# A macaron block (feed-forward, attention, feed-forward) with another order of work: gate rounds, engines and PSUM banks rearranged

## Chip, cores and metric

One Trainium2 chip, all 8 cores, one launch. Each core takes 4 of the 32 sequences and runs the same program on them; the cores don't talk to each other. The metric is the device time of the slowest core in microseconds.

## What is computed

Per sequence (256 tokens of width 128), with all weights shared:

```python
x = x + 0.5 * ffn(layernorm(x))
x = x + attention(layernorm(x))
x = x + 0.5 * ffn(layernorm(x))        # the same ffn weights again
# ffn(x) = mole2(relu(mole1(x))); a mole layer, 128 -> 512 -> 128:
gates = softmax(x @ R)                              # per token, 3 experts
out   = x @ W + b + (1/8) * sum_e gates[e] * ((x @ A[e]) @ B[e])   # rank 8
# attention: 16 heads, q and k of 16, v of 8; phi = 2nd-order Taylor feature map
A = tril(phi(q) @ phi(k).T)                         # equals (1 + s + s*s/2), s = q.k / 4
y = (A @ v) / (phi(q) . cumsum(phi(k)) + 1e-12);    out = y @ Wo
```

## The kernel before

The program is five streams written out by hand, one per engine (`@block.tensor`, `.vector`, `.scalar`, `.gpsimd`, `.sync`), each a list of calls with explicit waits on semaphores in front of them. An engine works its list in order; a wait holds back all that is behind it. The calls are small methods of `FeedForward` (one object `ff1`, one `ff2`) and `Attention` (`att`), with the sequence number 0 to 3 as argument. Nothing loops: the three layers of the four sequences are interleaved in each list. Names that matter:

- **Norms** (lines 82 to 119). `stats` and `mean_var` on VectorE; `rstd` on GpSimd (a power, L113), or `rstd_and_shift` (L116, L119), which also makes the shift that a norm on ScalarE needs. `norm` itself (two instructions of 128x128) is on VectorE (L94) or ScalarE (L104).
- **Feed-forward.** `xT` transposes on TensorE, `xT_hi` (ScalarE) and `xT_lo` (VectorE) split the result into two 16-bit parts. `hidden_hi`, `hidden_lo`, `adapters1` make the hidden layer in PSUM in two halves; `h_hi` (ScalarE, L278) and `h_lo` (VectorE, L252) split it; `second_hi`, `second_lo`, `adapters2` are layer two; `residual` adds to x on VectorE, or `y_out` on ScalarE (L281) and `residual` on GpSimd (L293) do.
- **Gate rounds.** The softmax gates of a layer and sequence are item (layer, sequence). Items are done in rounds of one or two: `logits` (L217, L221), `exps` (ScalarE, L272), `gates` (L230 to L245), then `zsT` transposes on TensorE (L325) and one copy per item by ScalarE (L275) or VectorE (L248). `adapters1` and `adapters2` need these.
- **Attention.** `project_hi/lo`, `qk_hi` (ScalarE, L483), `qk_lo` (VectorE, L436), `hi_again` (a second copy of the high part, 128x512 16-bit, L440 VectorE or L486 ScalarE), `stack` (8 transposes on TensorE, L562, and a copy of 128x1024, L443 VectorE or L489 ScalarE). Then per sequence 8 `scores` (TensorE), 8 `square` (ScalarE, L500, 128x768 each), 8 `mask` (GpSimd, L518), 4 `head_sums`, `sums`, `ytok`, `normalise`, `yT`, `output`, `residual` (L468).

PSUM has 8 banks, given by tables; `scores` takes two neighbouring ones. What is reused next in a bank has to wait for its readers. `warm_up` issues matmuls on zeros, whose result nobody reads.

Of the kernel before, what the change touches and what calls it, by code (L numbers as in the profile page):

```python
# [7 lines left out]
ALU = mybir.AluOpType  # L8
ACT = mybir.ActivationFunctionType
# [44 lines left out]
class Norm:  # L54


    def __init__(self, nc, ctx, name, mem):
# [15 lines left out]
        self.xn_act = sem("xn_act")  # L73

# [35 lines left out]
    def gpsimd(self, e, ops):  # L110
# [12 lines left out]
        ops.rstd, ops.rstd_and_shift = rstd, rstd_and_shift  # L123
# [244 lines left out]
class Attention(Norm):  # L368


    def __init__(self, nc, ctx, name, mem, banks):
# [10 lines left out]
        self.hi_again_act = sem("hi_again_act")  # L382
        self.stack_ps = sem("stack_ps")
# [128 lines left out]
    def gpsimd(self, e):  # L512
# [8 lines left out]
        ops.mask = mask  # L521
# [96 lines left out]
def program(nc, x, first, stack1, second, stack2, attention, out):  # L618
    with ExitStack() as ctx:
# [5 lines left out]
        def sem(name):  # L625
# [20 lines left out]
            for w in (m.awh, m.awl))  # L646
# [55 lines left out]
        def _(sp):  # L702
# [26 lines left out]
        def _(pool):  # L729
# [9 lines left out]
            for k in range(3):  # L739
                for layer in range(2):  # L740
# [8 lines left out]
            f1.rstd(0)  # L749
# [24 lines left out]
            pool.wait_ge(att.squares, 3)  # L774
# [12 lines left out]
            a.mask(0, 6)  # L787
            pool.wait_ge(att.squares, 8)
# [4 lines left out]
            a.mask(1, 1)  # L793
            pool.wait_ge(att.squares, 11)
# [12 lines left out]
            a.mask(2, 0)  # L807
            pool.wait_ge(att.squares, 18)
# [1042 lines left out]
```

## Time and profile before

| | us |
|---|---|
| median of 3 runs (lowest, highest) | 99.26 (99.22, 99.53) |
| the profiled execution | 100.08 |
| its slowest core, first to last instruction | 98.4 |
| busy: TensorE, VectorE, ScalarE, GpSimd | 87.3, 76.5, 66.5, 35.7 |

The profiled execution is one run, and its page shows core 5, the slowest. Between its span and its time lie 1.7 us of starting and ending. Matmul busy time counts each instruction to the end of its pipeline, so a TensorE that is busy all the time can still have room: its matmuls overlap.

### The profile page before, as it was taken

Reading aid. Unit: us, or ns where it says so; the run is one execution under the profiler, and the core shown is the slowest. Engines: PE = TensorE matmul, PEld = TensorE weight load, DVE = VectorE, ACT = ScalarE, POOL = GpSimd, SP = SyncE. Lnnn points to the kernel's source line nnn. Section 1 sums busy time; section 2 is a strip of 40 time slices with the busy share of each in tenths; the row PEclk is TensorE's granted clock in tenths of the full one; section 3 lists DMA queues with packets and bytes.
Section 4 is the critical chain, followed back from the end, with each engine's and each line's share of the span. In section 5 each row is a group of like instructions: output and inputs, shape, how many; then the busy total and the mean of one; then the engine's idle time right before and its main releaser. Section 6 shows DMA issues by size and latency. Waiting matters only on the chain.

```text
span 98.4 us, 2776 instructions; the slowest of 8 cores (96.6 to 98.4 us)
## 1 busy us (share of the span) xinstructions
PE 87.3 (89%) x1117; PEld 64.9 (66%) x1117; DVE 76.5 (78%) x269; ACT 66.5 (68%) x130; POOL 35.7 (36%) x74
## 2 busy tenths in 40 slices
PE   4979839989989989899999999999999999999550
PEld 1336628977588775656688567666568997799420
DVE  4359989479959999996868426988978997986971
ACT  6943597522768799979989989899971423565230
POOL 4502370400402005787523773379950202000220
PEclk9999996699999999999999999999999999999998
DMA  2798000000000000000000000000000000000014
GB/s 62 111 280 260 1 3 7 0 0 0 0 0 13 0 0 0 7 0 0 0 7 0 0 7 0 0 10 0 0 7 0 0 7 0 0 0 0 7 54 160
DMA packets 1965, 2.46 MB, mean 25 GB/s; under 512 B 224, under 2 KB 1600, under 8 KB 1952
## 3 DMA queue, kind: packets, MB, share of 16 engines
q1 hardware_dynamic: 1952, 2.28, 8.2%
q8 instruction: 9, 0.15, 0.6%
q14 instruction: 4, 0.03, 0.1%
HBM read 1.76 MB, written 0.52 MB: 23 GB/s over the span
## 4 chain that ended last, share of the span: by engine, by line
PE 50%; DVE 30%; ACT 6%; DMA 5%; POOL 3%; issue 2%; SPq 1%
PE ps L528 26%; PE ps L302 14%; PE ps L562 6%; DMA first_in<-first 5%; DVE ff_hl L252 4%; DVE qk L436 2%; DVE att_bn L82 2%; DVE x_sb L257 2%; DVE ff_zs_sb L245 2%; PE ps L532 2%; DVE att_xn_sb L94 1%; PE ps L325 1%; PE ps L597 1%; DVE q_stack L443 1%; DVE k_stack L443 1%
## 5 line engine op out<-in xcount | busy, mean ns | idle before, releaser
L500 ACT ACTIVATE G<-ps 128x768 f32<-128x768 f32 x32 | 24.3, 823 | 1.1 <-PE ps L528 1.0
L518 POOL TENSOR_SCALAR_AFFINE_SELECT G<-G 128x512 f32<-128x512 f32 x32 | 20.2, 643 | 12.0 <-ACT G L500 11.5
L528 PE MATMUL ps<-G,vf 128*32 128x256 f32 (+1 forms) x256 | 12.9, 330 | 0.0
L278 ACT ACTIVATE ff_hh<-ps 128x512 f16<-128x512 f32 x16 | 8.9, 593 | 4.4 <-PE ps L302 4.3
L302 PE MATMUL ps<-w2h,ff_hh 128*128 128x155 f16 x64 | 11.3, 246 | 0.0
L252 DVE SCALAR_TENSOR_TENSOR ff_hl<-ps,ff_hh 128x512 f16<-128x512 f32 x16 | 10.5, 683 | 1.0 <-ACT ff_hh L278 0.9
L302 PE MATMUL ps<-w2l,ff_hh 128*128 128x155 f16 x64 | 11.2, 246 | 0.0
L528 PEld LDWEIGHTS ps<-G,vf 128*32 128x32 f32 x256 | 6.9, 109 | 4.6 <-issue 1.0
L562 PE MATMUL ps<-ident,qk 128*128 128x128 f16 x128 | 8.8, 220 | 0.3 <-ACT G L500 0.3
L293 POOL TENSOR_TENSOR x_sb<-x_sb,ff_y_sb 128x256 f32<-128x256 f32 x3 | 2.2, 723 | 19.0 <-ACT ff_y_sb L281 19.0
L528 PE MATMUL ps<-q_stack,k_stack 64*128 64x128 f16 (+1 forms) x128 | 8.7, 246 | 0.2
L302 PE MATMUL ps<-ff_xh,w1h 128*128 128x256 f16 x32 | 7.8, 273 | 0.8 <-DVE w1l L857 0.7
L562 PEld LDWEIGHTS ps<-ident,qk 128*128 128x128 f16 x128 | 7.4, 98 | 1.5 <-issue 0.8
L113 POOL TENSOR_TENSOR ff_rs<-ff_ve,neg_half 128x2 f32<-128x2 f32 x6 | 4.1, 695 | 10.7 <-DVE ff_ve L90 10.7
L272 ACT ACTIVATE ff_ex<-ff_lg 128x12 f32<-128x12 f32 (+1 forms) x9 | 1.9, 212 | 8.8 <-DVE ff_lg L221 8.6
L302 PE MATMUL ps<-ff_xh,w1l 128*128 128x256 f16 x32 | 7.8, 272 | 0.0
L1390 PE MATMUL ps<-warm 128*128 128x512 f16 (+1 forms) x21 | 6.7, 452 | 1.2 <-DVE warm L859 1.2
L302 PE MATMUL ps<-w2h,ff_hl 128*128 128x155 f16 x64 | 7.2, 238 | 0.0
L325 PE MATMUL ps<-ident,ff_zs_sb 128*96 128x128 f16 x32 | 4.0, 226 | 3.6 <-DVE ff_zs_sb L245 3.6
L302 PEld LDWEIGHTS ps<-w2h,ff_hh 128*128 128x128 f16 x64 | 6.7, 105 | 0.4 <-ACT ff_hh L278 0.2
L302 PEld LDWEIGHTS ps<-w2l,ff_hh 128*128 128x128 f16 x64 | 6.7, 105 | 0.1
L528 PEld LDWEIGHTS ps<-q_stack,k_stack 64*128 64x128 f16 x128 | 4.0, 94 | 3.9 <-issue 1.9
(130 smaller groups left out, 219.3 us busy)
## 6 DMA issues: line engine op xcount, KB each, us to landing
x_sb<-x SPq DMA_DIRECT2D x4, 128.0 KB, 3.5
out_x<-x_sb SPq DMA_DIRECT2D x4, 128.0 KB, 1.8
aw_in<-attention SPq DMA_DIRECT2D x1, 384.0 KB, 5.4
second_in<-second SPq DMA_DIRECT2D x1, 310.0 KB, 5.0
stack_in<-stack SPq DMA_DIRECT2D x1, 192.0 KB, 4.7
first_in<-first SPq DMA_DIRECT2D x1, 141.5 KB, 4.7
first_in<-first SPq DMA_DIRECT2D x1, 128.0 KB, 4.7
stack_in<-stack SPq DMA_DIRECT2D x1, 48.0 KB, 5.0
```

What stands on the lines that cost most here:

```text
L82: last = e.bn_stats(self.bn[:, s, t, :], self.x_tile(s, t))
L113: e.tensor_tensor(self.rs[:, s, :], self.ve[:, s, :], self.m.neg_half[:, :], ALU.pow).then_inc(self.rstd, 1)
L252: e.scalar_tensor_tensor(out=self.hl[:, s, cs, :], in0=self.hidden_bank(s, k), scalar=0.0, in1=self.hh[:, s, cs, :], op0=ALU.max, op1=ALU. ...
L278: e.activation(self.hh[:, s, 2 * k:2 * k + 2, :], self.hidden_bank(s, k), ACT.Relu).then_inc(self.h_hi, 1)
L293: e.tensor_tensor(xs, xs, self.y_sb[:, s, :], ALU.add).then_inc(self.done_pool, 1)
L302: return e.matmul(out, lhsT, rhs, start=start, stop=stop, skip_group_check=True)
L325: last = e.transpose(self.zsT_bank(layer, s)[:, t * P:(t + 1) * P], self.zs_sb[:, r, i, t, :, :].rearrange("p k c -> p (k c)"), m.ident16[ ...
L500: e.activation(m.G[:, k, :, 0:SW], self.score_banks(b, k), ACT.Square, bias=1.0, scale=0.25 / (WS * WS)).then_inc(self.squares, 1)
L518: e.affine_select(out=g, in_=g, compare_op=ALU.is_ge, fill=0.0, base=0, pattern=[[0, SP], [1, P]], channel_multiplier=-1).then_inc(self.ma ...
L528: return e.matmul(out, lhsT, rhs, start=start, stop=stop, skip_group_check=True, **kw)
L562: last = e.transpose(self.stack_bank(b, which, half)[:, n, t * P:(t + 1) * P], rows, m.ident16[:, :])
L1390: pe.matmul(m.ps[:, 7, 0:columns], warm[:, 0:P], warm[:, 0:columns], start=True, stop=True, skip_group_check=True)
```

## The change

Counts of each kind of work stay the same; who does it, in which order, and in which banks, changes. The second feed-forward's gate rounds become (1,0) | (1,1) | (2,0)+(1,2) | (2,1)+(1,3) | (2,2)+(2,3), from (1,0)+(1,1) | (2,0)+(1,2) | (1,3) | (2,2)+(2,1) | (2,3). By engine:

- **norm**: VectorE 9, ScalarE 3, GpSimd 0 become VectorE 5, ScalarE 3, GpSimd 4 (ff1 2 and 3, att 1, ff2 3).
- **hi_again**: VectorE 6, ScalarE 2 become VectorE 5, ScalarE 1, GpSimd 2.
- **residuals of the feed-forwards by way of ScalarE and GpSimd**: three (ff1 3, ff2 0 and 1) become one (ff1 1); VectorE gets two more.
- **stack copies**: ScalarE 5, VectorE 11 become 4 and 12. **sums**: ScalarE 4, VectorE 4 become 3 and 5. **zsT copies**: ScalarE 10, VectorE 6 become 11 and 5.
- All bank tables and all five orders are new. Warm-up matmuls in ff1 stand elsewhere, and ten more stand before the last gate round's transposes.

```diff
+        def norm(s):                       # Norm.gpsimd
+            for t in range(ST):
+                last = e.tensor_scalar(self.xn_sb[:, s, t, :], self.x_tile(s, t), self.mv[:, s, t, 0:1],
+                                       self.rs[:, s, t:t + 1], ALU.subtract, ALU.mult)
+            last.then_inc(self.xn_pool, 1)
+        def hi_again(b, which):            # Attention.gpsimd
+            e.tensor_copy(m.qk[:, :, which, :, 2 - which, :], m.qk[:, :, which, :, 0, :]).then_inc(self.hi_again_pool, 1)
...
-        ff2 = FeedForward(nc, ctx, "ff2", m, [[(1, 0), (1, 1)], [(2, 0), (1, 2)], [(1, 3)], [(2, 2), (2, 1)], [(2, 3)]], {
+        ff2 = FeedForward(nc, ctx, "ff2", m, [[(1, 0)], [(1, 1)], [(2, 0), (1, 2)], [(2, 1), (1, 3)], [(2, 2), (2, 3)]], {
...
 @block.gpsimd
+            pool.wait_ge(att.qk_hi, 2)
+            a.hi_again(0, 1)
+            pool.wait_ge(att.rstd, 2)
+            a.norm(1)
             pool.wait_ge(att.squares, 1)
             a.mask(0, 0)
             pool.wait_ge(att.squares, 2)
             a.mask(0, 1)
-            pool.wait_ge(att.squares, 3)
+            pool.wait_ge(att.qk_hi, 3)
+            a.hi_again(1, 0)
             a.mask(0, 2)
...
             a.mask(3, 1)
+            pool.wait_ge(ff2.variance, 2)
+            f2.rstd_and_shift(1)
             pool.wait_ge(att.squares, 27)
             a.mask(3, 2)
...
 @block.scalar, from the second feed-forward half of ff1 to the first square
-            f1.h_hi(3, 0)
-            f1.h_hi(3, 1)
-            a.v_hi(0); a.v_full(0); a.qk_hi(0, 0); a.hi_again(0, 0); a.qk_hi(0, 1); a.hi_again(0, 1)
-            a.xT_hi(1); f1.exps(3); a.v_hi(1); a.stack(0, 0, 1); a.stack(0, 1, 0); f1.zsT(2, 3)
-            a.qk_hi(1, 0); f1.y_out(3); a.square(0, 0)
+            f1.y_out(1); f1.h_hi(3, 0); a.xT_hi(0); f1.h_hi(3, 1)
+            a.qk_hi(0, 0); a.qk_hi(0, 1); a.v_hi(0); a.v_full(0)
+            a.stack(0, 0, 0); a.stack(0, 0, 1); a.xT_hi(1); a.square(0, 0)
...
 @block.tensor, the same stretch (waits left out)
-            f1.adapters1(3, 0); f1.adapters1(3, 1); a.v(0); f1.second_lo(2, 1)
-            f1.second_hi(3, 0); a.project_hi/lo(0, 0); f1.second_lo(3, 0); a.project_hi/lo(0, 1)
-            f1.second_hi(3, 1); f1.second_lo(3, 1); a.xT(1); a.stack(0, 0, 0); a.stack(0, 0, 1)
-            a.v(1); a.stack(0, 1, 0); a.stack(0, 1, 1); f1.zsT(2, 2); f1.adapters2(2); f1.zsT(2, 3)
-            a.project_hi/lo(1, 0); f1.adapters2(3); a.scores(0, 0)
+            a.xT(0); f1.second_hi(2, 1); a.project_hi/lo(0, 0); a.project_hi/lo(0, 1); f1.second_lo(2, 1)
+            a.v(0); f1.second_hi(3, 0); a.stack(0, 0, 0); a.stack(0, 0, 1); a.stack(0, 1, 0)
+            f1.second_lo(3, 0); a.xT(1); f1.second_hi(3, 1); a.scores(0, 0)
+            f1.second_lo(3, 1); a.scores(0, 1); a.scores(0, 2); a.stack(0, 1, 1); a.project_hi/lo(1, 0)
...
 @block.tensor, the end
             f2.second_lo(3, 1)
-            f2.zsT(2, 1); f2.zsT(2, 2); f2.adapters2(1); f2.adapters2(2); f2.zsT(2, 3); f2.adapters2(3)
+            warm_up(10, 1)
+            f2.zsT(2, 2); f2.zsT(2, 3); f2.adapters2(2); f2.adapters2(3)
```

In the three stretches of ScalarE and TensorE above calls are put on one line each, and their waits are left out. At the start VectorE now makes `stats(1)` and the two small router weights before it norms sequence 1, and ScalarE norms sequence 0; GpSimd norms ff1's 2 and 3. The f2 norm of sequence 1 and 2 is on ScalarE, that of 1 between the squares (3,5) and (3,6). In TensorE's list `f2.hidden_hi(0, 0)`, `f2.z1` and `f2.hidden_lo(0, 0)` stand before `head_sums(3, 1)`; before the change no hidden matmul stood ahead of `head_sums(3, 3)`.

## Rows read from the trace of the kernel before

**Rows 1.** The cores: span and mean granted TensorE clock.

```profile
core 1: 97.1 us, clock 0.990
core 5: 98.4 us, clock 0.978
```

**Rows 2.** Stages of core 5: length, busy time (instructions) of PE, PEld, DVE, ACT, POOL; PEclk.

```profile
15.40:18.80 3.40, 3.40 (x28) 3.19 (x26) 2.77 (x9) 1.95 (x5) 1.20 (x3) 0.52 0.03 5
18.80:37.80 19.00, 17.42 (x211) 14.01 (x210) 15.86 (x61) 12.33 (x29) 1.91 (x4) 1.00 0.01 2
37.80:72.80 35.00, 34.36 (x555) 23.56 (x554) 27.09 (x74) 32.47 (x55) 22.85 (x36) 1.00 0.01 2
72.80:92.10 19.30, 19.05 (x249) 16.76 (x245) 16.55 (x68) 8.37 (x22) 2.01 (x3) 1.00 0.01 3
```

**Rows 3.** Timeline of core 1: last gate instruction of two rounds, first square.

```profile
12.79 0.26 DVE L245 TENSOR_TENSOR ff_zs_sb<-ff_zg,ff_zs_sb 128x96 f16<-128x96 f32 x1
20.46 0.26 DVE L245 TENSOR_TENSOR ff_zs_sb<-ff_zg,ff_zs_sb 128x96 f16<-128x96 f32 x1
36.60 0.82 ACT L500 ACTIVATE G<-ps 128x768 f32<-128x768 f32 x1
```

**Rows 4.** Timeline of core 5: start, gate rounds, adapters, a pair of `h_lo`, squares.

```profile
9.19 0.74 DVE L857 SCALAR_TENSOR_TENSOR b1s<-stack_in,row_scale,b1s 32x512 f16<-32x512 f32 x1
12.94 0.26 DVE L245 TENSOR_TENSOR ff_zs_sb<-ff_zg,ff_zs_sb 128x96 f16<-128x96 f32 x1
14.47 0.61 PE L302 MATMUL ps<-ff_zsT,b1s 96*128 96x256 f16 x4 [0.51 <-ACT ff_zsT L275]
21.70 0.26 DVE L245 TENSOR_TENSOR ff_zs_sb<-ff_zg,ff_zs_sb 128x96 f16<-128x96 f32 x1
25.71 0.26 DVE L245 TENSOR_TENSOR ff_zs_sb<-ff_zg,ff_zs_sb 128x96 f16<-128x96 f32 x1
29.89 1.28 DVE L252 SCALAR_TENSOR_TENSOR ff_hl<-ps,ff_hh 128x512 f16<-128x512 f32 x2
37.84 0.82 ACT L500 ACTIVATE G<-ps 128x768 f32<-128x768 f32 x1
63.63 7.28 ACT L500 ACTIVATE G<-ps 128x768 f32<-128x768 f32 x10
72.04 0.80 ACT L500 ACTIVATE G<-ps 128x768 f32<-128x768 f32 x1
```

**Rows 5.** Groups of equal shape: busy, mean ns; idle before them, what ended it.

```profile
L500 ACT ACTIVATE G<-ps 128x768 f32<-128x768 f32 x32 | 24.3, 823 | 1.1 <-PE ps L528 1.0
L489 ACT ACTIVATE q_stack<-ps 128x1024 f16<-128x1024 f16 x3 | 3.1, 1041 | 0.0
L483 ACT ACTIVATE qk<-ps 128x512 f16<-128x512 f32 x8 | 4.7, 603 | 0.4 <-PE ps L528 0.4
L104 ACT ACTIVATE ff_xn_sb<-x_sb,ff_nmr,ff_rs 128x128 f32<-128x128 f32 x4 | 1.8, 486 | 1.4 <-POOL ff_nmr L119 1.4
L518 POOL TENSOR_SCALAR_AFFINE_SELECT G<-G 128x512 f32<-128x512 f32 x32 | 20.2, 643 | 12.0 <-ACT G L500 11.5
L756 POOL MEMSET ones_tri<- 128x256 f16 x1 | 0.6, 627 | 0.0
L758 POOL TENSOR_SCALAR_AFFINE_SELECT ones_tri<-ones_tri 128x256 f16<-128x256 f16 x1 | 0.8, 783 | 0.1
L736 POOL TENSOR_SCALAR_AFFINE_SELECT ident<-ident 128x128 f32<-128x128 f32 x1 | 0.3, 297 | 0.2 <-POOL row_scale L734 0.2
```

**Rows 6.** Timeline of core 5: GpSimd and VectorE side by side near the end.

```profile
92.28 0.72 POOL L293 TENSOR_TENSOR x_sb<-x_sb,ff_y_sb 128x256 f32<-128x256 f32 x1 [10.08 <-ACT ff_y_sb L281]
92.31 0.81 DVE L245 TENSOR_TENSOR ff_zs_sb<-ff_zg,ff_zs_sb 128x96 f16<-128x96 f32 x1
```

**Rows 7.** Timeline of core 5: last matmuls of layer two, last residual.

```profile
91.62 0.44 PE L302 MATMUL ps<-w2h,ff_hl 128*128 128x155 f16 x4
95.79 0.42 DVE L257 SCALAR_TENSOR_TENSOR x_sb<-ps,x_sb 128x256 f32<-128x256 f32 x1 [0.38 <-PE ps L302]
```

More of the change, by code:

```diff
@@ L929, in _ @@
             a.stats(0)
-            dve.wait_ge(ff1.z2_ps, 2)
-            f1.logits(2)
             dve.wait_ge(att.stats, 1)
             a.mean_var(0)
-            dve.wait_ge(ff1.exps, 3)
-            f1.gates(2)
             dve.wait_ge(ff1.h_hi, 5)
             f1.h_lo(2, 0)
+            dve.wait_ge(att.rstd, 1)
+            a.norm(0)
             dve.wait_ge(ff1.h_hi, 6)
@@ L985, in _ @@
             a.stack(1, 0, 0)
+            dve.wait_ge(att.stack_ps, 6)
+            a.stack(1, 0, 1)
+            dve.wait_ge(ff1.y_ps, 3)
+            f1.residual(2)
+            dve.wait_ge(ff1.done, 2)
+            a.stats(2)
             dve.wait_ge(att.stats, 3)
@@ L989, in _ @@
             a.stack(1, 1, 0)
-            dve.wait_ge(ff1.done_pool, 1)
+            dve.wait_ge(att.stack_ps, 8)
+            a.stack(1, 1, 1)
+            dve.wait_ge(att.rstd, 3)
+            a.norm(2)
+            dve.wait_ge(ff1.y_ps, 4)
+            f1.residual(3)
+            dve.wait_ge(ff1.done, 3)
             a.stats(3)
@@ L1054, in _ @@
             f2.mean_var(1)
-            a.stack(3, 1, 1)
-            dve.wait_ge(att.sums_ps, 12)
-            a.sums(2, 1)
-            dve.wait_ge(ff2.rstd, 1)
-            f2.norm(0)
-            dve.wait_ge(ff2.rstd, 2)
-            f2.norm(1)
             dve.wait_ge(att.ytok_ps, 3)
@@ L1507, in _ @@
+            pe.wait_ge(ff1.h_lo, 7)
+            a.v(0)
+            f1.second_hi(3, 0, opens=True)
+            pe.wait_ge(att.hi_again, 1)
+            a.stack(0, 0, 0)
+            a.stack(0, 0, 1)
+            pe.wait_ge(att.hi_again_pool, 1)
+            pe.wait_ge(att.qk_lo, 2)
+            a.stack(0, 1, 0)
+            f1.second_lo(3, 0)
+            pe.wait_ge(ff1.h_lo, 8)
+            pe.wait_ge(att.xn_pool, 1)
+            a.xT(1)
             f1.second_hi(3, 1)
-            pe.wait_ge(ff1.h_lo, 8)
+            pe.wait_ge(att.stack_dve, 1)
@@ L1683, in _ @@
-            pe.wait_ge(att.squares, 30)
-            pe.wait_ge(ff2.xn, 2)
-            f2.xT(1)
-            a.scores(3, 7)
             pe.wait_ge(att.y, 3)
             a.yT(2)
+            pe.wait_ge(att.squares, 29)
+            a.scores(3, 6)
+            pe.wait_ge(att.squares, 30)
+            a.scores(3, 7)
+            pe.wait_ge(ff2.xT_hi, 1)
+            f2.hidden_hi(0, 0)
+            pe.wait_ge(ff2.xT_lo, 1)
+            f2.z1_hi(0, True)
+            f2.z1_lo(0)
+            f2.hidden_lo(0, 0)
@@ L1734, in _ @@
+            f2.hidden_lo(2, 0)
             pe.wait_ge(ff2.h_lo, 2)
             f2.second_lo(0, 1)
-            pe.wait_ge(att.done, 4)
-            f2.hidden_hi(1, 1)
-            f2.hidden_hi(2, 0)
-            f2.hidden_lo(1, 1)
-            f2.hidden_lo(2, 0)
-            f2.zsT(1, 1)
-            pe.wait_ge(ff2.xn, 4)
+            pe.wait_ge(ff2.h_hi, 3)
+            f2.second_hi(1, 0, opens=True)
+            f2.hidden_hi(2, 1)
+            pe.wait_ge(ff2.h_lo, 3)
+            f2.second_lo(1, 0)
```

1003 lines of the change are left out of this document (485 added, 518 removed), and 8 rows, old and new, of the table att.

## The prediction, made before the changed kernel was run

> **What bounds the kernel now.** I read the cores first [rows 1]. Core 5 sets this execution, with a mean clock of 0.978 against core 1's 0.990; the stages [rows 2] show why: from 15.4 to 18.8 us the clock was 0.52, that is near 1.2 GHz in place of 2.4 GHz, behind two idle stretches of TensorE (the adapter matmuls at 14.47 waited for gates that ended at 13.20) [rows 4]. Core 1 lay 0.15 us ahead of core 5 at the end of the first gate round and 1.24 ahead at the end of the second (12.79 and 12.94, 20.46 and 21.70), and still 1.24 at the first square (36.60, 37.84) [rows 3, 4]. So the slow clock cost core 5 1.1 us, once; everything behind it runs the same on both cores. Without it core 5 would span 97.3.
>
> Next the stages. From 37.8 to 72.8 ScalarE is busy for 32.47 of 35.00 us [rows 2]. TensorE shows 34.36, but with 24 of weight loads and overlapping pipelines: it has room. This stage runs at the pace of the 32 squares, 24.3 us of ScalarE [rows 5], and of the copies between them. From 72.8 to 92.1 TensorE is full (19.05 of 19.30) and ScalarE is busy for only 8.37. From 18.8 to 37.8, before the first square, TensorE is busy for 17.42 of 19.00, VectorE 15.86, ScalarE only 12.33 [rows 2]. That is the loss: the engine that bounds the next 35 us idles, since TensorE first finishes the whole first feed-forward. Then comes the tail, from the last layer-two matmuls at 91.62 to the end at 98.4 [rows 7].
>
> So I cost: when the first square starts, how long the stretch of squares is, what TensorE has left behind it, and the tail. I walked the new lists by hand, each step with its duration in the trace; times are for core 5 without the slow clock (first square at 37.84 - 1.1 = 36.75).
>
> **The start.** ScalarE norms sequence 0 (2 x 0.49) [rows 5] and VectorE goes straight to sequence 1 and the router weights; both z1 are in PSUM by about 9.0 us. `logits(0)` starts near 9.2, `stats`, `mean_var` of 2 and `stats` of 3 stand between it and `gates(0)`, which ends near 12.4 instead of 13.2; then the adapter stack's low part (0.74 [rows 4]) and the copy (0.3): adapters at 13.5 instead of 14.47, 1.0 us earlier. VectorE still has the low parts of the attention and second weights to make (0.96 + 0.80), so `second_hi(0,0)` starts near 15.25, hardly earlier than before, but TensorE has by then done 0.6 us more of its hidden matmuls.
>
> **From there to the first square.** VectorE in order: moments of 3, `xT_lo(2)`, four `h_lo` at 0.6 (two took 1.28) to 18.5, `logits(1)`, `xT_lo(3)`, `gates(1)` (1.35) to 20.65, about as before (21.70 + 0.26 - 1.1). Then `logits(2)` and `gates(2)` follow directly to 22.95; before, that round ended at 25.71 + 0.26 - 1.1 = 24.9 [rows 4]. From there: residual 0, stats, moments, rstd (0.7) and norm of att 0 to 25.7; transposes and xT_hi to 26.6; projections of q and k at once, `qk_hi(0,0)` at 27.65, `qk_hi(0,1)` to 28.9; `qk_lo` and the copy on VectorE to 30.2; `stack(0,0,*)` and `stack(0,1,0)` to 30.9; `second_lo(3,0)`, `xT(1)`, `second_hi(3,1)` to 32.0; scores, and the first square at 32.5. That is 4.2 us earlier. What was moved behind it are `second_lo(3,1)`, `v(1)`, the projections of sequence 1, the last stack and the last gate round of ff1 with adapters: TensorE work that now lies beside squares, where it has room.
>
> GpSimd is on this path twice: `hi_again(0,1)` and `norm(1)` of attention stand one behind the other, and `stack(0,1,0)` and `xT(1)` wait for them. The trace has neither operation on GpSimd. For the copy of 128x512 in 16 bits the nearest rows are 0.643 (128x512, 32-bit, one input) and twice the 0.627 or 0.783 of 128x256 in 16 bits, 1.25 or 1.57 [rows 5]. The walk above used 0.85; I take 1.25, nearest in type. Half a norm is 128x128 in 32 bits: 0.297 from the select of that shape, at most 0.72 (two inputs, 128x256) [rows 5, 6]; I take 0.42. The copy adds 0.4 at 1.25 and 0.7 at 1.57; the norm adds up to 0.6. I put the first square at 33.0, 3.7 us earlier (range 3.0 to 4.2).
>
> **The stretch of squares.** Before: 34.2 us from the first to the last square's start [rows 4], ten of them back to back taking 7.28, so 0.72 each, the rest copies and 2.5 us idle. After, ScalarE has between them one `qk_hi` (0.50, its mean of 0.60 less the overlap of 0.1 that the squares show) more, one `stack` (0.93) less, a `hi_again` (0.53), one 256-wide copy (0.28), a norm of two instructions (0.8) and an `exps` (0.1) more: +1.3 us. New idle: before (0,6) and (0,7) about 0.5 while VectorE makes stacks, about 0.4 around each of (1,4), (1,7) and (2,2), where all `head_sums` of sequence 1 and its sums stand ahead in TensorE's list, and the norm and transposes of ff2 before (3,6). I count 3.0 in place of 2.5. The stretch becomes 36.0, +1.8. `hi_again(1,0)` on GpSimd in front of `mask(0,2)` delays two masks by up to 0.6; `head_sums(0,1)`, who waits for them, is then 0.3 late. I add 0.2.
>
> **Behind the squares.** TensorE sets the pace. `hidden_hi(0,0)`, `z1(0)` and `hidden_lo(0,0)` are already done: six matmuls of 256 columns at 0.11 (four took 0.61 with the last one's pipeline) [rows 4] and the small ones, -0.8. Against it, `rstd_and_shift(1)` (1.3) stands before `mask(3,2)` and waits for VectorE until about 64.8, so the last four masks run 0.6 behind and `head_sums(3,3)` waits some 0.7 for the last, where before it waited little. The rounds of ff2 leave waits of 0.1 to 0.3 at `gates(2)` and `gates(3)`, about what it had before. Together -0.4 (range -0.8 to +0.4).
>
> **The tail.** The last round is now double and starts only when both y banks are complete, while before it was single but VectorE reached it 1 us late, behind the round before, in which one instruction took 0.81 instead of 0.26 beside a GpSimd residual [rows 6]. After `second_lo(3,1)`: logits, exps, gates 2.1, transposes and copy 0.7, adapters 0.4, two residuals 0.85: 4.1, against 95.79 + 0.42 - 92.06 = 4.15 [rows 7]. No gain, 0.1 lost if residuals 0 and 1 hold VectorE. The ten warm-up matmuls (about 1.1 us) fit in the 2.1 in which TensorE waits.
>
> **Sum**: -3.7 + 1.8 + 0.2 - 0.4 = -2.1 us; a path walked meets fewer collisions than the chip, but it has also no credit for the four norms and the copy that VectorE sheds (some 2 us, in stages where it was 83 to 87% busy), so I leave it: -2.2. The profiled execution took 100.08 for a span of 98.4, 1.7 on top; the median of 99.26 fits a slowest core of 97.6, one without the slow clock. So 99.26 - 2.2 = **97.1 us**; for this case alone 95.8 to 98.4.
>
> A rule of the Trainium skill speaks against the moves to GpSimd. What the row shows: an instruction of VectorE with two SBUF inputs took 0.55 us longer beside 0.72 us of GpSimd [rows 6], that is 0.76 us lost per us of GpSimd. "GPSIMD Engine Reference", Key points, says that GpSimd shares its SBUF interfaces with VectorE and contends with instructions in a two-port mode or with two SBUF inputs; the trace agrees. The change adds eight norm halves and two copies (3.4 + 2.5) and drops two residuals (1.4): 4.5 us more. With a third of VectorE's time in such instructions that is 4.5 x 0.76 / 3 = 1.1 us; if all of it lay on the path, 98.2.
>
> **Rivals.**
> *The slow clock comes back.* For it: TensorE still idles about 0.6 and 0.6 us at 11.7 to 13.4, and one of eight cores fell with idle stretches of 1.3 and 0.5. Against: the stretches are shorter. As the slowest core counts, it costs 1.1: 98.2 us. Chance 0.14.
> *The stretch of squares takes it all.* The earlier first square is worth nothing if TensorE, in order and with deferred work between the scores, lets ScalarE wait. Each sequence would need 0.5 us more idle than I count. For it: VectorE is busy for 27.09 of these 35 us and ScalarE for 32.47 [rows 2], so a late copy is not caught up. Against: in the walk TensorE catches up. 99.2 us. Chance 0.12.
> *GpSimd's queue becomes the bound* (slower than before). Masks, copies, norms and powers stand in one list; its added work is 4.5 us at my prices, 7.3 at the high ends. Prices at the upper bounds cost 0.7 + 0.6 on the way to the first square and 0.6 at the masks; the stretched VectorE instructions 1.1. It loses once all this passes 2.2, with the masks late by more than ScalarE's lead: above 1.6 us per copy or 0.8 per norm half. Then about 3.0 more: 100.1 us. Chance 0.14. It is not likelier, since GpSimd was busy for 22.85 of 35.00 us [rows 2].
>
> **How the numbers follow.** Forecast 0.60 (97.1), slow clock 0.14 (98.2), no gain 0.12 (99.2), GpSimd 0.14 (100.1). 0.3%, about what a measurement can tell from no change, is 0.3 us. Faster: 0.60 + 0.14 + 0.03 = 0.77; within: 0.07; slower: 0.14 + 0.02 = 0.16. The range takes in the first three cases and the early end of the forecast: 95.5 to 99.6.
>
> **What would show it.** First square near 33 us in the trace of after (36.6 to 37.8 before) and last near 69; TensorE busy less than 16 us of the stretch behind `head_sums(3,3)`. GpSimd's copy near 1.25 and norm half near 0.4. `zs` of ff1's rounds near 12.4, 20.6 and 23. Wrong if the idle time of ScalarE between squares is above 4 us, if masks end more than 1 us behind their squares in a row, or if the clock falls in any stage where TensorE is full.

## The result, and the profile after

The changed kernel takes 99.28 us (median of 20 runs) against 99.51 for the kernel before (20 runs beside it): a ratio of 0.997 with a 95% interval of 0.9956 to 0.9984, 0.3% faster where 2.2% was forecast. The ratio is taken without the few runs in which some cores ran at a lower clock. Its profiled execution took 99.13 us, with core 7 the slowest.

The cores of after, to be read against [rows 1]:

```profile
core 1: 97.0 us, clock 0.986
core 6: 96.6 us, clock 0.990
core 7: 97.4 us, clock 0.987
```

The timeline of after on core 7, at the places of [rows 3, 4, 6, 7]:

```profile
11.28 2.23 POOL L126 TENSOR_SCALAR ff_xn_sb<-x_sb,ff_mv,ff_rs 128x128 f32<-128x128 f32 x2
11.76 0.31 DVE L252 TENSOR_TENSOR ff_zs_sb<-ff_zg,ff_zs_sb 128x96 f16<-128x96 f32 x1
13.95 0.60 PE L309 MATMUL ps<-ff_zsT,b1s 96*128 96x256 f16 x4
20.31 0.26 DVE L252 TENSOR_TENSOR ff_zs_sb<-ff_zg,ff_zs_sb 128x96 f16<-128x96 f32 x1
22.65 0.26 DVE L252 TENSOR_TENSOR ff_zs_sb<-ff_zg,ff_zs_sb 128x96 f16<-128x96 f32 x1
29.73 0.62 POOL L530 COPY qk<-qk 128x512 f16<-128x512 f16 x1
30.33 1.58 POOL L126 TENSOR_SCALAR att_xn_sb<-x_sb,att_mv,att_rs 128x128 f32<-128x128 f32 x2
33.32 0.81 ACT L508 ACTIVATE G<-ps 128x768 f32<-128x768 f32 x1 [0.44 <-PE ps L539]
...
70.92 1.53 ACT L508 ACTIVATE G<-ps 128x768 f32<-128x768 f32 x2
90.63 0.44 PE L309 MATMUL ps<-w2h,ff_hl 128*128 128x155 f16 x4
93.02 0.26 DVE L252 TENSOR_TENSOR ff_zs_sb<-ff_zg,ff_zs_sb 128x96 f16<-128x96 f32 x1
94.35 0.76 DVE L264 SCALAR_TENSOR_TENSOR x_sb<-ps,x_sb 128x256 f32<-128x256 f32 x2 [0.38 <-PE ps L309]
```

The first square starts at 33.32, where core 1 of before had 36.60 and core 5, with its slow clock, 37.84. The last starts at 71.61: the second of the two at 70.92, by the windows below. So the 3.3 us are gained (3.6 between the kernels' median cores, 36.5 and 32.9), and lost again before the last square. The stretch between the two takes 34.20 to 34.22 us on every core of before and 38.28 to 38.30 on every core of after, so one profiled execution of each is enough to place the loss.

The windows of before, core 5, between the starts of the squares (0,0), (1,0), (1,4), (2,0), (3,0) and the last, then the whole (columns as in [rows 2]):

```profile
37.84:46.83 8.99, 8.53 (x132) 5.70 (x130) 7.91 (x25) 8.37 (x14) 7.16 (x11) 1.00 0.01 2
46.83:52.97 6.14, 6.14 (x98) 4.68 (x90) 4.87 (x11) 5.67 (x11) 2.66 (x4) 1.00 0.01 3
52.97:56.62 3.65, 3.64 (x66) 2.39 (x62) 2.05 (x5) 3.41 (x6) 2.07 (x4) 1.00 0.00 0
56.62:65.69 9.07, 8.94 (x154) 6.37 (x150) 6.10 (x18) 8.19 (x14) 4.75 (x8) 1.00 0.01 3
65.69:72.04 6.35, 6.30 (x100) 3.89 (x104) 5.69 (x16) 6.02 (x11) 6.21 (x11) 1.00 0.01 3
37.84:72.04 34.20, 33.56 (x534) 23.03 (x536) 26.62 (x73) 31.67 (x53) 22.85 (x36) 1.00 0.01 2
```

The same of after, core 7:

```profile
33.32:43.66 10.34, 9.82 (x150) 6.44 (x149) 8.03 (x27) 8.66 (x14) 5.97 (x10) 1.00 0.01 2
43.66:50.01 6.35, 6.13 (x72) 4.22 (x72) 5.71 (x17) 5.86 (x14) 3.63 (x6) 1.00 0.01 3
50.01:56.95 6.94, 6.94 (x127) 4.95 (x124) 6.47 (x15) 5.52 (x9) 2.54 (x4) 1.00 0.01 2
56.95:65.17 8.22, 8.05 (x140) 5.82 (x136) 5.99 (x18) 7.54 (x12) 5.38 (x9) 1.00 0.01 3
65.17:71.61 6.44, 6.44 (x104) 4.24 (x104) 4.39 (x16) 6.29 (x11) 5.14 (x10) 1.00 0.00 0
33.32:71.61 38.29, 37.38 (x580) 25.66 (x583) 30.58 (x89) 33.87 (x57) 22.66 (x37) 1.00 0.01 2
```

The last lines hold the argument. The stretch grew by 4.1 us. So did TensorE's busy time (33.56 to 37.38, 46 matmuls and transposes more) and VectorE's (26.62 to 30.58); ScalarE's grew by 2.2. TensorE is busy 98% of the stretch in both kernels, but each matmul is counted to the end of its pipeline, so this share does not say how much more work it could take. I call the five sections 1 to 5. In section 1 1.35 us are lost, in section 2 0.2, in section 3, where 127 TensorE instructions stand in place of 66, 3.3; in section 4 0.85 come back, and section 5 loses 0.1.

### The profile page after: what moved, and what is told of

The parts are those of the page before. It is cut to its first block, busy times and chain, and to the rows that moved or that the text cites. A ratio compares the mean times of both kernels' runs of the same rounds, so it can differ in the third digit from the quotient of the medians.

```text
span 97.4 us, 2801 instructions; the slowest of 8 cores (96.6 to 97.4 us)
## 1 busy us (share of the span) xinstructions
PE 86.9 (89%) x1129; PEld 64.3 (66%) x1129; DVE 76.3 (78%) x263; ACT 65.4 (67%) x126; POOL 42.0 (43%) x82
## 4 chain that ended last, share of the span: by engine, by line
PE 48%; DVE 21%; POOL 10%; DMA 6%; ACT 5%; issue 3%; SPq 3%; POOLq 1%; DVEq 0%
PE ps L539 23%; PE ps L309 15%; DMA x_sb<-x 6%; PE ps L573 5%; DVE att_xn_sb L95 3%; POOL ff_xn_sb L126 3%; POOL att_rs L114 3%; ACT G L508 2%; PE ps L313 2%; POOL att_xn_sb L126 2%; DVE x_sb L264 2%; DVE att_bn L83 1%; POOL ff_rs L114 1%; DVE ff_zs_sb L252 1%; DVE ff_hl L259 1%
## 5 line engine op out<-in xcount | busy, mean ns | idle before, releaser
L1397 PE MATMUL ps<-warm 128*128 128x256 f16 (+1 forms) x33 | 9.0, 402 | 1.2 <-DVE warm L876 1.2
L309 PE MATMUL ps<-w2h,ff_hh 128*128 128x155 f16 x64 | 10.1, 231 | 0.0
L309 PE MATMUL ps<-w2l,ff_hh 128*128 128x155 f16 x64 | 10.1, 232 | 0.0
L114 POOL TENSOR_TENSOR ff_rs<-ff_ve,neg_half 128x2 f32<-128x2 f32 x5 | 3.5, 700 | 10.7 <-DVE ff_ve L91 10.7
L282 ACT ACTIVATE ff_zsT<-ps 96x256 f16<-96x256 f16 x11 | 4.0, 377 | 4.8 <-PE ps L332 4.8
L114 POOL TENSOR_TENSOR att_rs<-att_ve,neg_half 128x2 f32<-128x2 f32 x4 | 2.9, 718 | 9.2 <-DVE att_ve L91 9.1
L309 PE MATMUL ps<-w2h,ff_hl 128*128 128x155 f16 x64 | 6.7, 232 | 0.0
L1397 PEld LDWEIGHTS ps<-warm 128*128 128x128 f16 x33 | 3.7, 117 | 4.4 <-issue 2.7
```

The lines of the kernel that those rows point to most:

```text
L114: e.tensor_tensor(self.rs[:, s, :], self.ve[:, s, :], self.m.neg_half[:, :], ALU.pow).then_inc(self.rstd, 1)
L282: e.activation(self.zsT[layer - 1][:, s, :], self.zsT_bank(layer, s), ACT.Copy).then_inc(self.zsT_act, 1)
L309: return e.matmul(out, lhsT, rhs, start=start, stop=stop, skip_group_check=True)
L1397: pe.matmul(m.ps[:, bank, 0:columns], warm[:, 0:P], warm[:, 0:columns], start=True, stop=True, skip_group_check=True)
```

## The experiments

Every kernel below is after, with one edit, unless it says before. "Stretch" is first to last square start, on core 0; it repeats within 0.03 us between cores. An "image" in the recorded texts is a sequence, and each theory (T1 to T10) is told in the text where it first appears. The stage behind it runs to the start of the last residual: 23.07 us in after, 95.79 - 72.04 = 23.75 in before [rows 4, 7]. Total ratios are to the kernel before.

**One engine made lighter at a time.** First GpSimd, TensorE (in both kernels) and ScalarE.

```diff
 # e1: mask
-g = ...[:, 0:2 * SP:2, :];    pattern=[[0, SP], [1, P]]
+g = ...[:, 0:2 * SP:2, 0:16]; pattern=[[0, SP], [1, 16]]
 # e2 (after), e3 (before): project_hi
-mm(out, m.axh[:, b % 2, tok], m.wqkl[:, cols], False, False)
+if b == 0:
+    mm(out, m.axh[:, b % 2, tok], m.wqkl[:, cols], False, False)
 # e4: @block.scalar
-a.hi_again(1, 1)            # now on GpSimd behind mask(0, 2)
-f2.norm(1)                  # now on VectorE ahead of yT_lo(2)
```

> The kernel after, but every mask on GpSimd clears only 16 of the 128 columns of its diagonal blocks, so part of the masking is left out and GpSimd loses most of its work between the first and the last square (38.3 us in the trace of after, 34.2 before). Theory T1 (TensorE, in order, is the second bound of that stretch: 2.8 us of TensorE work was moved into it): the masks were not what the chain waited for, the stretch stays within 0.4 us of 38.3 and the total within 0.5 us. Rival T2 (GpSimd: its queue, or its work beside VectorE's normalisations, which took 0.90 to 1.27 us beside masks against 0.60 us alone): VectorE's normalisations in the stretch fall to about 0.6 us each and the stretch falls by 1.0 to 2.0 us. Rival T3 (ScalarE's own contents, 33.9 us against 31.7): no change.

> The kernel after without the products of the low parts of the q and k weights for images 1 to 3: 12 matmuls of 256 columns, about 1.3 us of TensorE work (0.107 us each), are left out, all between the first and the last square; no other engine has less to do. T1 (TensorE is a bound there): the stretch of 38.3 us falls by 0.8 to 1.3 us, the total by as much. T2 (GpSimd) and T3 (ScalarE's contents): under 0.3 us.

> The same 12 matmuls left out of the kernel before, whose stretch of squares took 34.2 us with 2.5 us of ScalarE idle and 29.5 us of TensorE work. T1: here TensorE has 4.7 us to spare, so that the stretch falls by less than in the kernel after, 0 to 0.5 us. T2 and T3: under 0.3 us in both kernels. If both kernels lose 1 us, the moved work is not what set them apart.

> The kernel after with two pieces of ScalarE's work in the stretch given away: the second copy of k of image 1 (0.62 us) goes to GpSimd, the second feed-forward's normalisation of image 1 (two halves, 0.77 us) to VectorE; nothing is left out. T3 (ScalarE's contents set the stretch): it falls by 1.1 to 1.4 us. T1: ScalarE only idles longer in the first half, where TensorE comes late, so the stretch falls by 0 to 0.6 us, from the second half, where the squares do stand back to back. T2: GpSimd has one copy more, so the stretch grows by up to 0.5 us.

Measured:

- e1: 37.42 us, 0.86 less (section 1 by 0.31, section 2 by 0.56; total ratio 0.989). That lies between what T1 allowed (0.4) and what T2 asked for (1.0 to 2.0).
- e2: 38.07, 0.21 less, all of it in section 1. T1 in its first form, that TensorE's work counts one to one, fell: 1.3 us of it were worth 0.2.
- e3: 34.09, 0.12 less. Ten of the twelve products lie in the stretch of before (524 TensorE instructions in place of 534).
- e4: 37.51, 0.77 less, all in section 5, where the norm left ScalarE. That is more than T1's 0.6 and less than T3's 1.1. The copy that left ScalarE in section 1 changed nothing. The edit also spared GpSimd the shift that a norm on ScalarE needs. The last square came earlier because the norm no longer stood ahead of it in ScalarE's list, but the stage behind the squares became 1.8 us longer, so the total rose (1.007): the end mark of the stretch moved, and nothing was won.

In e1 VectorE's norms beside the masks fell as T2 said:

```profile
42.58 0.60 DVE L95 TENSOR_SCALAR att_xn_sb<-x_sb,att_mv,att_rs 128x128 f32<-128x128 f32 x2 [0.45 <-POOL att_rs L114]
45.62 0.64 DVE L95 TENSOR_SCALAR att_xn_sb<-x_sb,att_mv,att_rs 128x128 f32<-128x128 f32 x2
```

In after the same pairs take longer:

```profile
43.53 0.90 DVE L95 TENSOR_SCALAR att_xn_sb<-x_sb,att_mv,att_rs 128x128 f32<-128x128 f32 x2 [0.82 <-POOL att_rs L114]
46.71 1.27 DVE L95 TENSOR_SCALAR att_xn_sb<-x_sb,att_mv,att_rs 128x128 f32<-128x128 f32 x2 [0.45 <-POOL att_rs L114]
```

Yet 11.3 us less of GpSimd bought only 0.86 us, and sections 3 to 5 did not move.

**Two at once, and the order.**

```diff
 # e5: e1 and e2 together
 # e6: @block.gpsimd
+pool.wait_ge(att.variance, 3); a.rstd(2)     # from behind a.mask(0, 6)
 a.mask(0, 6)
 # e7: @block.tensor; in @block.scalar square(1, 4) and square(1, 5) move up likewise
 a.ytok(0)
+a.scores(1, 4)                               # from behind a.yT(0)
 a.project_hi/lo(2, 0); a.project_hi/lo(2, 1)
+a.scores(1, 5)                               # from behind a.project_lo(3, 1)
 ...
 a.head_sums(1, 2)
+a.scores(2, 0)                               # banks 4, 5; from behind a.head_sums(1, 3)
 # e8: ff1.norm(2), ff1.norm(3), att.norm(1), ff2.norm(3), att.hi_again(0, 1), (1, 0):
 #     from @block.gpsimd to @block.vector
```

> Both omissions at once in the kernel after: masks of 16 instead of 128 columns (alone: stretch of squares 38.28 to 37.42 us) and the 12 products of the low parts of the q and k weights of images 1 to 3 (alone: 38.28 to 38.07 us). Theory T4 (two chains end together: TensorE's own order, and the one over GpSimd's masks and reciprocal roots and VectorE's normalisations of images 2 and 3; taking from one alone gives only the little by which it leads): together they give clearly more than the sum of 1.07 us, 1.5 to 2.2 us, so a stretch of 36.1 to 36.8 us. Rival T5 (neither matters beyond what each showed, the rest is the order in which ScalarE takes its instructions): no more than the sum, a stretch of 37.2 us or more.

> The kernel after with one swap in GpSimd's queue: the reciprocal root of attention image 2 (its variance is there at 41.48 us in the trace of after, and it starts at 42.82 us) goes ahead of the mask of pair 6 of image 0. Nothing is left out. T4: the normalisation of image 2 starts up to 0.8 us earlier (VectorE is then bound by two stack copies that end at 42.71 us), and TensorE's own order, which led by 0.86 us less, takes over: the stretch falls by 0.4 to 0.8 us. T5: under 0.2 us.

> The kernel after with three score products moved ahead on TensorE: pairs 4 and 5 of image 1 stand right behind the token products of image 0 and among the projections of image 2, ahead of that image's y transposes, and ScalarE squares them there; pair 0 of image 2 goes to banks 4 and 5 and stands ahead of the last head sums of image 1. Nothing is left out. T4 says that the 3.6 us between the starts of the squares (1,3) and (1,4), and the 3.0 us between (1,7) and (2,0), are made by what stands ahead of them in the two queues: ScalarE idles 1.0 to 2.0 us less and the stretch falls by 0.5 to 1.5 us. T5's other form, that the instructions which ScalarE has between the squares set the stretch whatever their order: under 0.3 us.

> The kernel after with GpSimd's four normalisations and its two second copies of k and q back on VectorE, at the places where TensorE needs them (one part of the change undone). By the normalisations' prices in the trace of after GpSimd takes 0.78 to 1.2 us for a half, VectorE 0.2 to 0.3 us. If giving them to GpSimd was a loss (rival T2), the total falls by 0.5 us or more; if it was a gain, VectorE's 2.4 us more put the first square 0.5 to 1.5 us later and the total rises. In the stretch of squares itself only one copy moves (0.3 us of VectorE): T4 expects its length within 0.4 us of 38.3 us.

Measured:

- e5: 36.91, 1.37 less: more than the sum of 1.07, less than T4's threshold, so neither side of that test holds as written. With short masks the 12 products were worth 0.51 in place of 0.21.
- e6: 38.21, 0.07 less, against T4's 0.4. The norm of image 2 did start 0.9 us earlier, but the residual of image 3 behind it then waited for TensorE's adapter products, and the next reciprocal root came only 0.14 us earlier.
- e7: 39.06, 0.78 more; total ratio 1.005. T4 had forecast 0.5 to 1.5 less. Section 2 fell by 2.4 us, section 3 rose by 2.3, and section 4 by 0.9. ScalarE had its squares earlier, and nothing came of it. So how the loss splits between sections 2 and 3 depends on where the squares stand among TensorE's work; the sections show where time passes, not what costs it.
- e8: 38.50 in the stretch and 0.57 more behind it; total ratio 1.007 (1.0043 to 1.0096). So handing norms and copies to GpSimd was worth 0.8 us to the change from the first square on, about 1.0 us by the totals (1.007 against 0.997), and the handing over is not where the loss comes from.

**Parts of the moved work.**

```diff
 # e9
-f1.logits(3); f1.exps(3); f1.gates(3); f1.zsT(2, 2); f1.zsT(2, 3)
-f1.adapters2(2); f1.adapters2(3)
 # e10: head_sums, b == 1 and j odd
-m.G[..., c0:c0 + LEN - n0]
+m.G[..., c0:c0 + 16]
 # e11
 a.head_sums(1, 1)
+a.scores(2, 0)                               # banks 4, 5
 a.head_sums(1, 2); a.head_sums(1, 3)
-a.scores(2, 0)
 # e12: @block.tensor; f2.logits(0) on VectorE moves back likewise
-f2.hidden_hi(0, 0); f2.z1_hi(0, True); f2.z1_lo(0); f2.hidden_lo(0, 0)
 a.head_sums(3, 1); ...; a.head_sums(3, 3)
+f2.hidden_hi(0, 0); f2.z1_hi(0, True); f2.z1_lo(0); f2.hidden_lo(0, 0)
```

> The kernel after without the part of the first feed-forward that the change has left for the stretch of squares, in full for its last round: the gates of the second layer of images 2 and 3 (logits, exponentials, gates: about 2.3 us of VectorE, 0.2 us of ScalarE), their four transposes and copies (0.3 us of VectorE, 0.4 us of ScalarE) and the four adapter products of images 2 and 3 are left out; the residuals take the second products without them. Theory T6 (the stretch pays for what was moved into it, because VectorE, ScalarE and TensorE all stand near their limit there and each works in order): the stretch of 38.28 us falls by 1.0 to 2.0 us, nearly all of it ahead of the eighth square (10.34 us now, 9.00 us before). Rival T7 (only the order behind the twelfth square costs): the first eight squares gain less than 0.3 us.

> The kernel after where the second and the fourth block of image 1's head sums take only 16 of their 256 and 128 columns, so that half of these sums is left out: about 1.2 us less of TensorE, in one place, between the scores (1,7) and (2,0), and nothing less on the other engines. In the trace of after TensorE works without a pause from 49.4 to 57 us there, 127 matmuls and transposes from the start of square (1,4) to that of (2,0), which take 6.94 us against 3.65 us before. T6 and T7 alike: the way from (1,4) to (2,0) falls by 0.6 to 0.9 us (ScalarE is idle 0.81 us ahead of (2,0), and busy before that). T5, that ScalarE's own order sets it: no change. What the stretch as a whole keeps of it tells whether TensorE is still the last behind (2,0): 0.5 us or more if it is not.

> The kernel after with one move: scores (2,0) go to banks 4 and 5 and stand ahead of the third and fourth block of image 1's head sums, as in the kernel before, where the two blocks stood behind them. Nothing is left out. T7 (order): the square (2,0) comes up to 0.8 us earlier, by the end of the stack copy on ScalarE at 56.14 us, and the stretch falls by 0.3 to 0.8 us. T6 (amount): (2,0) comes earlier, but (2,1), (2,2) do not, since TensorE has the same work ahead of them: the stretch stays within 0.2 us of 38.28 us.

> The kernel after with one part of the change undone: the second feed-forward's first products of image 0 (z1, and half of its hidden layer, about 1 us of TensorE) and its first logits stand behind the last head sums again instead of between the squares. Nothing is left out. T6: the last seven squares (6.44 us, ScalarE busy 6.29 us of them) had room for it, so the stretch falls by 0.1 us at most, and the stage behind the squares grows from 23.07 us by 0.4 to 1.0 us: this part of the change is a gain. Rival: it took TensorE's time in the stretch too, and the stretch falls by 0.3 us or more.

Measured:

- e9: 37.72, 0.56 less (section 1 by 0.69, section 2 longer by 0.13): half of what T6 asked for, and against T7.
- e10: 38.29, no change at all, which only T5 had (e15 below speaks against T5's reason).
- e11: 38.52, 0.24 more: (2,0) came 0.94 us earlier and section 4 took 1.17 more. T7 is out; T6 had it in kind, a little past its 0.2.
- e12: 38.29, no change, and the stage behind the squares 0.74 longer: that part of the change is a gain. It also says how little the busy share tells: section 5 shows TensorE busy for 6.44 of 6.44 us, and it does about 1 us of work there that costs the stretch nothing.

In e10 the block of head sums did shorten, and the timeline says what came in its place:

```profile
53.48 2.00 PE L539 MATMUL ps<-G,vf 128*32 128x256 f32 x64
55.77 0.41 DVE L460 COPY YT<-ps 128x256 f32<-128x256 f32 x1
56.24 0.50 PE L539 MATMUL ps<-q_stack,k_stack 64*128 64x256 f16 x8 [0.76 <-DVE YT L460]
56.62 0.81 ACT L508 ACTIVATE G<-ps 128x768 f32<-128x768 f32 x1 [0.81 <-PE ps L539]
```

In after the 64 matmuls take 2.81 us and the scores follow at once. Here they end 0.8 us sooner, and the scores wait 0.76 for a copy in VectorE's queue. Both queues are due at (2,0) at about the same time.

**Is it VectorE, both, or ScalarE after all?**

```diff
 # e13: VectorE, b >= 2
-m.qk[:, :, which, :, 1 + which, :];    m.stack[which][..., 0:LEN]        # qk_lo; stack
+m.qk[:, :, which, 0:4, 1 + which, :];  m.stack[which][..., 0:LEN // 4]
 # e14: e13, e10 and e2 together
 # e15 (after), e16 (before): square, b >= 1
-e.activation(m.G[:, k, :, 0:SW], self.score_banks(b, k), ACT.Square, ...)
+e.activation(m.G[:, k, :, 0:SW // 2], self.score_banks(b, k)[:, :, 0:SW // 2], ACT.Square, ...)
 # e17: e1, e14 and e15 together
 # e18: e6, and
-a.norm(3)        # @block.vector
+a.norm(3)        # @block.scalar, behind qk_hi(2, 0); a.v(2) ahead of a.xT(3) on TensorE
```

> The kernel after with less on VectorE behind square (1,3): for images 2 and 3 its low parts of q and k take a quarter of the heads and its stack copies a quarter of the columns, so that part of these is left out (7 instructions of 0.6 us ahead of square (2,0), 10 in all; about 0.4 us less each). In the trace of after VectorE is busy 6.47 of the 6.94 us between the squares (1,4) and (2,0), and 30.6 us of the whole stretch against 26.6 us before. Theory T8 (VectorE's queue is the bound there, ahead of TensorE, as the half head sums, which changed nothing, suggest: scores (2,0) then waited for VectorE's copy of the sums): the way from (1,4) to (2,0) falls by 0.8 to 2 us. Theory T9 (VectorE and TensorE end together there, so that neither alone gives more than a little): it falls by 0 to 0.4 us.

> The kernel after with the omissions of three runs at once: VectorE's shortened low parts and stack copies of images 2 and 3, half of image 1's head sums (alone: 0.00 us of the stretch) and the 12 products with the low parts of the q and k weights (alone: 0.21 us, none of it behind the eighth square). T9: what neither engine gave alone comes now, the way from (1,4) to (2,0) falls by 1.2 to 2.2 us, more than the two parts together. T8: no more than with VectorE's part alone. If neither: ScalarE's own instructions, 5.52 us of 6.94, and the time from one engine to the next set it.

> The kernel after where each of the 24 squares of images 1 to 3 takes the first half of its columns (image 0 in full): half of these squares is left out, about 0.33 us of ScalarE each, 7.9 us in all. In after the way from square (1,0) to the last takes 27.95 us. Theory T8/T9 (in after the queues of VectorE and TensorE set the pace as much as ScalarE does): it falls by 1.5 to 4 us only. Rival T3 (ScalarE's work is the bound, its idle time only follows from it): it falls by 5 us or more.

> The same halved squares in the kernel before, where the way from square (1,0) to the last takes 25.21 us and ScalarE is idle 2.5 us of the whole stretch. T8/T9: before was bound by ScalarE, with room on the two others, so it falls by more than after does, 4 to 6 us. If both fall alike, the room of the other engines is not what sets the two kernels apart, and ScalarE's 2.2 us more of work and the places of its waits are.

> The kernel after with all omissions at once: masks of 16 columns, no products with the low parts of the q and k weights for images 1 to 3, half of image 1's head sums, VectorE's shortened low parts and stack copies of images 2 and 3, and halved squares of images 1 to 3. Alone these gave 0.86, 0.21, 0.00, 0.11 and 0.82 us of the stretch of 38.28 us, 2.0 us together. Theory T9 (TensorE's in-order queue is the bound of the stretch, and each of the other engines stands just behind it, so that no omission alone is worth its size): the five together give clearly more than 2.0 us, a stretch of 33.0 to 35.8 us. Rival T10 (the time is in the path from engine to engine, not in any engine's amount): 36.0 us or more.

> An attempt at a better kernel, nothing left out: after, with the normalisation of attention image 3 on ScalarE (idle there, and its halved squares changed nothing until the twelfth) instead of VectorE, where it takes 1.27 us beside the masks ahead of the y of image 0; GpSimd makes the shift for it; image 2's reciprocal root goes ahead of the mask (0,6); TensorE takes v of image 2 ahead of the transposes of image 3. T9: the y transposes of image 0 start up to 0.4 us earlier than 15.7 us behind the first square, and the stretch falls by 0.2 to 0.5 us, the total to about 98.9 us. T10: the same, or more. If TensorE's queue ahead of the y transposes is full without it, 0.0 to 0.1 us.

Measured: e13 38.17, section 3 shorter by 0.11 (T9; T8 is out). e14 37.38, section 3 by 0.78 where its parts alone gave 0.11, 0.00 and 0.00, which is T9's kind, short of its 1.2. So TensorE and VectorE are tied ahead of (2,0): either alone gives next to nothing there, the omissions together 0.78. The window of section 3 in e13 and in e14:

```profile
49.78:56.62 6.84, 6.84 (x127) 4.96 (x124) 4.00 (x15) 5.53 (x10) 2.54 (x4) 1.00 0.01 2
```

```profile
49.33:55.49 6.16, 5.87 (x122) 3.91 (x120) 3.97 (x15) 5.50 (x10) 2.54 (x4) 1.00 0.00 0
```

With 2.5 us less on VectorE, TensorE is still busy for all of 6.84. Then the finding. The whole stretch in e16, before with halved squares:

```profile
37.89:72.16 34.27, 33.49 (x534) 23.15 (x536) 27.03 (x73) 25.02 (x53) 22.53 (x36) 1.00 0.01 2
```

And in e15, after with halved squares:

```profile
34.09:71.56 37.47, 36.73 (x572) 25.55 (x575) 29.72 (x89) 27.27 (x58) 22.26 (x37) 1.00 0.01 2
```

ScalarE has 6.6 us less to do in both, and before takes 34.27 us in place of 34.20. After loses 0.8, of it 0.5 in sections 4 and 5, and 0.3 come back behind the squares (23.36 in place of 23.07). All figures that were forecast miss (1.5 to 4, and 5 or more, for after; 4 to 6 for before). The squares set the length of the stretch in neither kernel. One piece of ScalarE's list does count in after, the norm ahead of the last two squares, as e4 showed. The chain of waits of before (the work that ended last, followed back from the last instruction, here in the window between the first and the last square) had said so. Its shares by line (the view shows such a line up to a fixed length only):

```profile
by line: PE ps L528 62.9%; PE ps L562 11.7%; DVE qk L436 3.5%; DVE k_stack L443 3.5%; PE ps L597 3.0%; DVE att_xn_sb L94 2.8%; DVE att_bn L82 2.3%; PE ps L532 1.9%; DVE qk L440 1.8%; PE ps L306 1.8%; DVE q_stack L443 1.7%; DVE att_ve L90 1.
```

The same for after, and for e1:

```profile
by line: PE ps L539 49.6%; PE ps L573 11.6%; ACT G L508 6.1%; DVE att_xn_sb L95 5.7%; PE ps L309 3.7%; POOL att_rs L114 3.6%; PE ps L608 2.7%; issue 1.8%; POOL G L526 1.7%; DVE ff_zs_sb L252 1.5%; DVE att_bn L83 1.3%; DVE yn L468 1.1%; PE p
```

```profile
by line: PE ps L539 69.5%; PE ps L573 14.8%; ACT G L508 6.3%; PE ps L309 3.3%; PE ps L608 2.2%; PE ps L543 1.6%; PE ps L332 1.3%; PE ps L313 1.0%; issue 0.4%
```

The chain of before changes engines once in the main. It is VectorE's queue for the first 5.9 us, and TensorE's from there, with one residual of VectorE; no piece of it is ScalarE's:

```profile
42.74 0.94 DVE att_xn_sb L94 x2
43.73 0.44 PE ps L532 x2
44.17 4.22 PE ps L528 x64
```

In after it starts with the late gate round (33.70 to 36.14, mostly VectorE), goes over TensorE to 41.3, then over a square, a mask, two reciprocal roots and VectorE's norms of images 2 and 3, and is TensorE's from 49.0 on, but for two squares. Where e1 shortens the middle, TensorE's lines come to 94% of a stretch of 37.4 us.

A line of TensorE in the chain means that its in-order queue was the last thing waited for. It does not mean that each matmul in it costs its time: e3 took ten matmuls out of before and got 0.12 us, e2 twelve out of after and got 0.21.

e17, with all omissions, takes 35.07 us, 3.2 less than after where the parts alone gave 2.0: inside the 33.0 to 35.8 of T9 in the form it has there (TensorE's queue the bound, each other engine just behind it), against T10. Its window:

```profile
32.92:67.98 35.06, 34.41 (x560) 23.68 (x562) 24.62 (x89) 27.00 (x57) 11.49 (x37) 1.00 0.01 2
```

So the queues are tied: taking from all of them gives more than the parts. That TensorE comes first among them is read from the chains alone; its busy share is 98% here as well.

e18 38.81, 0.53 more, total ratio 1.001 (0.9986 to 1.0032): the norm put ScalarE's queue on the path at that place (the chain runs through ScalarE for 5.3 us without a break, from (1,0) to the norm), so ScalarE has little room there either. T9's gain for it was wrong. No kernel tried beats after: e6 was nearest, 99.28 us, ratio 0.998 (0.9944 to 1.0014).

## Why the prediction was wrong

**Start: half right.** Adapters at 13.95 in place of 13.5. The transposes of image 2 stand ahead of them and waited for GpSimd's norm, 1.1 us a half where I had taken 0.42. The gate rounds did not mind.

**Way to the first square: right in time, in part by luck.** Rounds ended at 20.57 and 22.91 (forecast 20.65 and 22.95), the first square came at 33.3 (33.0). Two prices were wrong and cancelled: the copy took 0.62, not 1.25, and the pair of norm halves 1.58, not 0.84.

**The stretch of squares: the step that failed.** I forecast +1.8 and +0.2, it became +4.1. "This stage runs at the pace of the 32 squares", and "TensorE shows 34.36 ... it has room" [rows 2], were a wrong reading: halving 24 squares leaves before where it was. So I added up ScalarE's instructions (+1.3 forecast, +2.2 in the trace) and its idle time (3.0 forecast, 4.4), and booked the work moved behind the first square at nothing, "where it has room". ScalarE's idle time was no term of a sum; it was what the other queues left over. The prediction also named new idle of 0.5 and three times 0.4 us, which is 1.7, and counted 0.5 of it without a reason; it became 1.9. Its own sign of being wrong, more than 4 us idle between squares, came true.

What the moved work costs is shown for one part: without the late gate round the stretch is 0.6 shorter (e9). It can't be read off TensorE's busy time, which grew by 3.8 us: the share of 98% stands in e17 too, with 20 instructions fewer and a stretch 3.2 us shorter. After has 46 TensorE instructions more in the stretch, among them 14 of 256 columns and 14 transposes and matmuls of 128; at the steps between their starts in the trace, 0.11 and 0.06 us, all 46 come to about 3 us, an estimate. The queue did not take them for nothing, and it did not charge them one to one either (e2, e12).

The page "Perfetto Trace Analysis" of the Trainium skill, section "Identifying the Most-Contended Engine", says that the engine with the highest occupancy is the most contended, and that TensorE's headroom is judged by its share of peak arithmetic and the busy share of its weight loads. By occupancy and weight loads the bound is ScalarE (31.67 of 34.20 us) with TensorE at 23.03, which is how I read it. The runs disagree: 6.6 us less on ScalarE gave nothing in before.

**Behind the squares, with the tail: right in kind.** 23.07 in place of 23.75, 0.7 us gained (forecast 0.4); e12 puts 0.74 on the early first products of the second feed-forward. In the tail, from the end of the last layer-two matmul to that of the last residual 94.35 + 0.76 - 91.07 = 4.04 us went by (forecast 4.1), and the last gate instruction took its 0.26, without a GpSimd residual beside it.

**The sum** by the trace: -3.3 + 4.1 - 0.7 = +0.1 us, and -0.2 with the median cores' 3.6, beside -0.23 between the medians. That is the rival "the stretch of squares takes it all", 99.2 us: in time, and in the main in kind. It asked for 2.0 us of idle above the count; there were 1.4, and 0.9 more of ScalarE's own work. The slow clock was not the cause: after's cores show 0.984 to 0.993, with spans of 96.6 to 97.4. GpSimd's queue did not become the bound, though its norm half cost what that rival asked for (0.79 to 1.1 us against 0.8): its copy took 0.62 where the rival asked for 1.6, and the moves to it gained 0.8 to 1.0 us (e8). The rule of "GPSIMD Engine Reference" in the Trainium skill, Key points, that GpSimd and VectorE share their SBUF interfaces, fits the norms (0.60 and 0.64 us beside short masks, 0.90 and 1.27 beside full ones). My price of 1.1 us for it was one-sided, since it weighed the contention without the work that VectorE shed.

**What stays open.** No run put all the moved work back ahead of the first square, so the 4.1 us are not split between its amount and its order. Shown are these: 0.6 by the late gate round (e9), none by the second feed-forward's products (e12), and TensorE and VectorE tied ahead of (2,0) (e10, e13, e14). The 0.9 that goes with the masks (e1) is not shown to be part of the loss, since before was not run with short masks, and the parts are not known to add. So most of the 4.1 us has no cause of its own that a run shows.

## What to carry to other kernels

Ask of the engine that looks like the bound what the chain of waits says of it, and halve its work once before costing by it: an engine can be busy 93% of a stage and hold none of it. A move that starts a stage earlier by deferring work into it is worth only what the stage's in-order queues have free, so charge each moved instruction to its queue first. Where several queues stand near their limit, taking from one shows nothing; take from two or more together before calling any of them innocent. A busy share near 100% on TensorE did not tell its room here.

## What the hardware showed unasked

A reciprocal root of 128x2 values on GpSimd takes as long as a mask of 128x512:

```profile
42.19 0.63 POOL L526 TENSOR_SCALAR_AFFINE_SELECT G<-G 128x512 f32<-128x512 f32 x1 [0.98 <-ACT G L508]
42.79 0.71 POOL L114 TENSOR_TENSOR att_rs<-att_ve,neg_half 128x2 f32<-128x2 f32 x1
```

A norm half of 128x128, with two scalars per partition, took GpSimd 0.79 to 1.1 us, more than a 16-bit copy of 128x512 (0.62). In these three kinds of instruction the size of the operand said little about the time.
